# A pre-norm decoder layer on one core: small vectors and the last batch's outputs handled by TensorE, some GpSimd work on VectorE, and new instruction orders

**Trace summary.** The page is one execution under the profiler, slowest core; times in us unless marked ns, Lnnn a source line. Parts: engine busy times, 40 slices in busy tenths (PEclk is TensorE's granted clock), DMA queues, the critical chain, the costliest instruction groups (busy, mean ns, idle before and its releaser), DMA issues.

```text
span 610.5 us, 13557 instructions
## 1 busy us (share of the span) xinstructions
PE 537.2 (88%) x4327; PEld 445.3 (73%) x4327; DVE 421.0 (69%) x923; ACT 337.4 (55%) x684; POOL 275.4 (45%) x320
## 2 busy tenths in 40 slices
PE   6398997999899898979898989989898899798996
PEld 6385766787778677777777778777778686576785
DVE  4178685968877595969686886959594969573230
ACT  3251465757484656666574838485665657454511
POOL 5036113445444536453553535363645554425353
PEclk9699999999999899999999999999998999999999
DMA  4546636372737456463736465565656463611300
GB/s 123 103 89 105 89 80 124 90 129 69 150 59 171 68 115 124 104 136 87 123 80 134 73 128 106 110 126 97 122 107 121 109 98 85 117 43 58 96 23 18
DMA packets 74473, 60.88 MB, mean 100 GB/s; under 512 B 16032, under 2 KB 72384, under 8 KB 74432
## 3 DMA queue, kind: packets, MB, share of 16 engines
q1 hardware_dynamic: 74432, 60.36, 48.7%
HBM read 17.57 MB, written 12.85 MB: 50 GB/s over the span
## 4 chain that ended last, share of the span: by engine, by line
PE 44%; DMA 18%; DVE 14%; SPq 10%; issue 7%; POOL 4%; ACT 3%; POOLq 0%; DVEq 0%; ACTq 0%
PE work L890 11%; PE tailb L890 8%; PE score L1007 7%; PE max L995 6%; PE outb L1022 6%; DVE mx L1174 6%; DMA hden<-o_dram 4%; DMA QX<-QS 3%; DMA QX<-mxT 3%; DMA o_dram<-OU 3%; SPq L485 3%; PE work L898 2%; DMA cin<-in_ctx 2%; DMA OR<-r_dram 2%; DVE h L1122 2%
## 5 line engine op out<-in xcount | busy, mean ns | idle before, releaser
L1174 DVE TENSOR_REDUCE mx<-max 128x2 f32<-128x512 f32 x256 | 167.0, 682 | 14.3 <-PE max L995 12.2
L789 ACT ACTIVATE E<-score 128x512 f32<-128x512 f32 x256 | 144.7, 597 | 45.1 <-PE score L1007 42.0
L995 PE MATMUL max<-KX,QX 128*128 128x512 f32 x256 | 103.8, 441 | 12.1 <-DVE mx L1174 4.3
L1007 PE MATMUL score<-QX,KX 128*128 128x256 f32 x512 | 97.3, 294 | 18.6 <-DMA QX<-mxT 12.4
L1007 PEld LDWEIGHTS score<-QX,KX 128*128 128x128 f32 x512 | 78.0, 191 | 32.7 <-ACT E L789 13.3
L995 PEld LDWEIGHTS max<-KX,QX 128*128 128x128 f32 x256 | 45.5, 189 | 40.7 <-DVE mx L1174 23.7
L1022 PE MATMUL outb<-E,VX 128*32 128x256 f32 x1024 | 66.8, 387 | 0.0
L664 POOL TENSOR_TENSOR OD<-OD,OR 128x256 f32<-128x256 f32 x32 | 23.4, 732 | 70.9 <-DMA OR<-r_dram 46.5
L688 POOL TENSOR_TENSOR step<-act 128x512 f32<-128x512 f32 x16 | 16.6, 1041 | 63.1 <-ACT act L821 63.1
L1022 PEld LDWEIGHTS outb<-E,VX 128*32 128x32 f32 x1024 | 27.8, 110 | 23.2 <-issue 5.2
L1144 DVE TENSOR_REDUCE nmax<-work 128x2 f32<-128x512 f32 x15 | 10.4, 691 | 45.8 <-PE work L890 45.8
(11 more groups left out here) (159 smaller groups left out, 1177.6 us busy)
## 6 DMA issues: line engine op xcount, KB each, us to landing
KX<-KS SPq DMA_DIRECT2D x96, 128.0 KB, 4.1
QX<-QS SPq DMA_DIRECT2D x96, 128.0 KB, 4.7
o_dram<-OU SPq DMA_DIRECT2D x32, 256.0 KB, 2.2
xin<-in_x SPq DMA_DIRECT2D x16, 256.0 KB, 2.8
x1b_late<-x1b SPq DMA_DIRECT2D x16, 256.0 KB, 3.3
OD<-o_dram SPq DMA_DIRECT2D x32, 128.0 KB
OR<-r_dram SPq DMA_DIRECT2D x32, 128.0 KB
out<-ff SPq DMA_DIRECT2D x16, 256.0 KB, 4.1
```

Source lines behind the costliest of these rows:

```text
L789: act_e.activation(E[:, h % PB, :], scoreb[h % 2][:, :], ACT.Exp, scale=HEAD_SCALE).then_inc(exp_done, 1)
L995: ins = pe.matmul(max_bank(name)[:, :], QX[n][:, i, tile(t)], KX[n][:, i:H:HB, :], start=True, stop=True)
L1007: ins = pe.matmul(scoreb[h % 2][:, T * t:T * (t + 1)], KX[n][:, h, tile(t)], QX[n][:, h % HB, :], start=True, stop=True)
L1174: dve.tensor_reduce(mx[:, t, i:H:HB], max_bank(name)[:, :].rearrange("p (h k) -> p h k", h=2), AX.X, ALU.max).then_inc(max_taken, 1)
```

**Old kernel.**

| what | value |
|---|---|
| measured, median of 3 | 617.0 us |
| profiled execution, its own time | 612.25 us |
| profiled execution, span | 610.5 us |
| mean granted TensorE clock | 0.979 |
| PE busy | 537.2 us (88%) |
| DVE busy | 421.0 us (69%) |
| ACT busy | 337.4 us (55%) |
| POOL busy | 275.4 us (45%) |
| chain that ended last | PE 44%, DMA 18%, DVE 14%, issue queue of SP 10% |

**Computes.**

```python
# per batch: x is [256, 256], ctx is [256, 128]
h = layernorm(x)
q, k, v = h @ W_query, h @ W_key, h @ W_value
x = x + softmax(q @ k.T / 16, over keys) @ v
h = layernorm(x)                       # cross-attention, 16 heads of 16
qh, kh, vh = h @ Wq + bq, ctx @ Wk + bk, ctx @ Wv + bv
x = x + concat_heads(softmax(qh @ kh.T / 4) @ vh) @ Wo + bo
h = layernorm(x)                       # feed-forward
prev = h shifted by one token, zero at the first
r = sigmoid((mu_r * h + (1 - mu_r) * prev) @ W_r)
kk = relu((mu_k * h + (1 - mu_k) * prev) @ W_k) ** 2
out = x + r * (kk @ W_v)
```

**Patch.** Four things are changed in the code, and every list of pieces is new.

1. The six small vectors are each fetched as one row. ScalarE reorders two of them; products with a row or an element of ones turn four into columns and spread two over the partitions; VectorE copies them out of PSUM. The old bias detour over DRAM is gone.
2. For the last batch, head outputs and sums aren't written to DRAM: `pick` multiplies them by a selection matrix into the layout of `proj`, and VectorE takes reciprocals and multiplies.
3. In the drain, the GpSimd steps of the last batch, and of the one before it from `step` on, are VectorE pieces; the square of the key is a ScalarE piece for the two. The last batch's `gate` product has a bank of its own (`scoreb[0]`) and comes after `key`.
4. The pad of the second key buffer is a VectorE memset ahead of its list; `q_stack1.0` is issued by ScalarE.

```diff
 # sync
-                elif name == "bias":
-                    for n, a in enumerate((bk, bq)):
-                        for t in range(ND):
-                            sp.dma_start(bias_dram[n, P * t:P * (t + 1)].rearrange("(d b) -> d b", d=DK),
-                                         a[P * t:P * (t + 1)].rearrange("(b d) -> d b", b=HB),
-                                         allow_slow_non_contiguous=True).then_inc(bias_written, 16)
-                elif name == "mu":
-                    for t, a in ((mur_c, mu_r), (muk_c, mu_k)):
-                        sp.dma_start(t[:, :], a.rearrange("(t p) -> p t", p=P), allow_slow_non_contiguous=True)\
-                            .then_inc(loaded["small"], 16)
-                elif name == "bvo":
-                    for t, a in ((bv_r, bv), (bo_r, bo)):
-                        sp.dma_start(t[:, :], a.partition_broadcast(P)).then_inc(loaded["small"], 16)
...
+            def fetch_small():
+                for name, a in (("bk", bk), ("bq", bq), ("bv", bv), ("bo", bo), ("mur", mu_r), ("muk", mu_k)):
+                    sp.dma_start(line[name], a.unsqueeze(0)).then_inc(small_loaded, 16)
 # gpsimd
             def pad(n):
-                pool.memset(QX[n][:, :, :].bitcast(F32), 0.0)
-                pool.memset(KX[n][:, :, :].bitcast(F32), 0.0).then_inc(ready_pad, 1)
+                ins = pool.memset(QX[n][:, :, :].bitcast(F32), 0.0)
+                if n == 0:
+                    ins = pool.memset(KX[0][:, :, :].bitcast(F32), 0.0)
+                ins.then_inc(ready_pad, 1)
...
                 elif name == "v_lo":
-                    if in_loop(b):
-                        pool.wait_ge(LN[3]["s_h"], b - 2)
                     low_of(v_full, V, b, v_hi, v_split)
...
                 elif name == "mix_lo":
-                    if in_loop(b) and k == 0:
-                        pool.wait_ge(mix_ready[1], b + 1)
                     mix_low(b, k)
 # scalar
+            def key_square(b):
+                act_e.wait_ge(tail_taken, tail_uses("key", b))
+                act_e.wait_ge(act_lo, b)
+                act_e.activation(act2[:, :, :], act[:, :, :], ACT.Square).then_inc(act2_ready, 1)
+            def turn_biases():
+                act_e.wait_ge(small_loaded, 6 * 16)
+                act_e.activation(probs[0:1, :, :].rearrange("p a (t d b) -> p (a t) d b", b=HB, d=DK),
+                                 step[0:1, :, :].rearrange("p a (t b d) -> p (a t) d b", b=HB, d=DK), ACT.Copy)\
+                    .then_inc(small_turned, 1)
 # tensor
+            def small_products():
+                pe.wait_ge(small_turned, 1)
+                pe.wait_ge(small_loaded, 6 * 16)
+                pe.wait_ge(ones_set, 1)
+                for i, name in enumerate(("bk", "bq", "mur", "muk")):
+                    for t in range(ND):
+                        src = probs[0:1, i, :] if name in ("bk", "bq") else line[name]
+                        pe.matmul(maxb[0][:, ND * i + t:ND * i + t + 1], src[:, P * t:P * (t + 1)], ones[:, 0:1],
+                                  start=True, stop=True)
+                for i, name in enumerate(("bv", "bo")):
+                    ins = pe.matmul(maxb[1][:, D * i:D * (i + 1)], ones, line[name], start=True, stop=True)
+                ins.then_inc(small_filled, 1)
+            def pick(b, t):
+                pe.wait_ge(out_taken, 2 * b + t + 1)
+                pe.wait_ge(max_taken, max_uses("turn", b))
+                pe.wait_ge(chosen, 1)
+                for g in range(2):
+                    for i in range(2):
+                        ins = pe.matmul(maxb[t][64 * g:64 * (g + 1), T * i:T * (i + 1)],
+                                        probs[:, 0, 64 * i:64 * (i + 1)], OU[:, 2 * t + g, :], start=True, stop=True)
+                ins.then_inc(picked[t], 1)
 # vector
+            def pick_reciprocals(b, t):
+                dve.wait_ge(picked[t], 1)
+                dve.wait_ge(cat_ready[t], b)
+                dve.reciprocal(OR[:, t, :], maxb[t][:, T:2 * T]).then_inc(pick_inverse[t], 1)
+            def pick_divide(b, t):
+                ...
+                dve.tensor_tensor(OD[:, t, :], maxb[t][:, 0:T], OR[:, t, :], ALU.mult).then_inc(cat_ready[t], 1)
+            def divide_low(b, t): ...      # as the functions of GpSimd, on VectorE
+            def token_step(b): ...
+            def mix_low(b, n): ...
+            def key_low(b): ...
+            def last_sum(b): ...
...
+            dve.memset(KX[1][:, :, :].bitcast(F32), 0.0).then_inc(padded, 1)
             run(dve, "vector", piece)
```

The start of the fill and the end of the drain:

```diff
 FILL sync
-        fetch0.0 fetch1.0 fetch4.0 load_x.0 fetch2.0 load_x.1 load_c.0 fetch3.0 fetch7.0 fetch6.0 fetch10.0
+        fetch0.0 fetch1.0 smalls.0 load_x.0 load_c.0 fetch11.0 fetch10.0 fetch3.0 load_x.1 fetch4.0 fetch2.0
...
 DRAIN tensor
-        ... warm13.13 value.13 head0.15 head1.15
-        warm3.15 head2.15 head3.15 head4.15 head5.15 weigh0.15 head6.15 head7.15 proj.14 head8.15 head9.15
-        weigh1.15 head10.15 head11.15 warm4.15 head12.15 head13.15 head14.15 h3T.14 head15.15 weigh2.15
-        weigh3.15 warm23.14 gate.14 warm6.14 key.14 warm23.14 value.14 warm20.15 proj.15 warm27.15 h3T.15
-        warm33.15 gate.15 warm6.15 key.15 warm23.15 value.15
+        ... gate.13 turn.15 warm3.13 key.13 warm8.15 head0.15 head1.15 warm3.15 head2.15
+        warm4.13 value.13 head3.15 head4.15 warm3.15 head5.15 proj.14 head6.15 head7.15 warm3.15 head8.15
+        head9.15 weigh0.15 weigh1.15 h3T.14 head10.15 head11.15 pick0.15 head12.15 weigh2.15 head13.15 gate.14
+        head14.15 head15.15 key.14 weigh3.15 warm3.15 pick1.15 value.14 warm8.15 proj.15 warm27.15 h3T.15
+        warm26.15 key.15 gate.15 warm9.15 value.15
```

The loop's lists for PE and GpSimd (those of the other engines are new in the same way):

```diff
 ORDER gpsimd
-        step@5 mix_lo0@5 mix_lo1@5 rstd2@2 act_sq@5 act_lo@5 divide0@4 last_sum@5 divide1@4 cat_lo0@4 cat_lo1@4
-        res_bias@2 values@2 rstd1@0 rstd3@4 v_lo@1
+        mix_lo0@5 rstd2@2 mix_lo1@5 act_sq@5 act_lo@5 divide0@4 divide1@4 cat_lo0@4 cat_lo1@4 last_sum@5
+        values@2 res_bias@2 rstd3@4 rstd1@0 v_lo@1 step@4
 ORDER tensor
-        head13@3 max5@2 out@1 head14@3 head15@3 max6@2 weigh2@3 weigh3@3 max7@2 max8@2 gate@4 max9@2 max10@2
-        h2T@1 max11@2 key@4 max12@2 max13@2 qT@1 max14@2 max15@2 turn@2 hT@0 value@4 ctxT@0 gT@0 head0@2 head1@2
-        v@0 head2@2 head3@2 t@0 head4@2 head5@2 proj@3 head6@2 kT@0 head7@2 weigh0@2 max0@1 head8@2 pT@0 max1@1
-        head9@2 weigh1@2 h3T@3 head10@2 max2@1 max3@1 head11@2 vx@0 max4@1 head12@2
+        max5@2 head13@3 out@1 head14@3 max6@2 head15@3 weigh2@3 weigh3@3 max7@2 max8@2 gate@4 max9@2 max10@2
+        max11@2 h2T@1 max12@2 key@4 max13@2 max14@2 qT@1 max15@2 turn@2 hT@0 value@4 ctxT@0 gT@0 head0@2 head1@2
+        v@0 head2@2 head3@2 t@0 head4@2 head5@2 proj@3 head6@2 kT@0 head7@2 max0@1 weigh0@2 max1@1 head8@2 pT@0
+        head9@2 weigh1@2 head10@2 h3T@3 max2@1 max3@1 head11@2 vx@0 max4@1 head12@2
```

More of the change, by code:

```diff
@@ L59 @@
[L59 to L63, removed]
@@ L74 @@
-    "scalar": """
[L75 to L95, removed]
@@ L96 @@
-    "tensor": """
[L97 to L120, removed]
-        head9.5 weigh1.5 h3T.4 max2.6 head10.5 max3.6 head11.5 vx.7 max4.6 head12.5""",
@@ new lines @@
+        rec_read1.0 o_write0.1 load_c.5 den_read0.1 k_stack1.3 q_zero.3 o_write1.1 load_x.5 rec_write0.1
+        val_read0.1 den_read1.1 k_stack0.3 val_read1.1 rec_read0.1 rec_write1.1 rec_read1.1 q_stack1.3
+        q_stack0.3 rows.2 load_c.6 res_late.2 o_write0.2 store.0 val_read0.2 load_x.6 den_read0.2 q_zero.4
+        o_write1.2 k_stack1.4 rec_write0.2 den_read1.2 k_stack0.4 q_stack0.4 rec_write1.2 q_stack1.4 rec_read1.2
+        rec_read0.2 rows.3 val_read1.2 o_write0.3 den_read0.3 res_late.3 k_stack1.5 rec_write0.3 o_write1.3
@@ new lines @@
+        k_stack0.5 res_late.4 den_read1.3 store.1 load_x.7 rec_read0.3 rows.4 val_read1.3 rec_write1.3
+        q_stack1.5 rec_read1.3 val_read0.3 q_stack0.5 q_zero.5 res_late.5 o_write0.4 den_read0.4 store.2
+        load_c.7""",
+    "gpsimd": """
+        pad0.0 rstd1.0 rstd1.1 pad1.0 v_lo.0 res_bias.0 values.0 rstd2.0 rstd1.2 v_lo.1 rstd2.1 rstd1.3
+        res_bias.1 values.1 v_lo.2 res_bias.2 rstd2.2 values.2 divide0.0 divide1.0 cat_lo0.0 cat_lo1.0 rstd1.4
+        v_lo.3 rstd3.0 step.0 rstd2.3 mix_lo0.0 mix_lo1.0 act_sq.0 act_lo.0 divide1.1 divide0.1 cat_lo1.1
+        cat_lo0.1 last_sum.0 values.3 res_bias.3 rstd3.1 v_lo.4 step.1 mix_lo0.1 rstd1.5 rstd2.4 values.4
+        mix_lo1.1 act_sq.1 act_lo.1 res_bias.4 divide0.2 cat_lo0.2 divide1.2 cat_lo1.2 last_sum.1 rstd3.2 v_lo.5
+        step.2 mix_lo1.2 mix_lo0.2 rstd2.5 rstd1.6 act_sq.2 act_lo.2 divide1.3 divide0.3 cat_lo1.3 cat_lo0.3
+        last_sum.2 values.5 res_bias.5 v_lo.6 rstd3.3 rstd1.7 step.3""",
@@ L175 @@
+        max_take7@2 max_take8@2""",
 }
@@ new lines @@
+        k_stack1.14 q_zero.14 o_write1.12 k_stack0.14 den_read1.12 rec_write0.12 val_read1.12 val_read0.12
```

(104 more changed lines are left out.)

268 lines of the change are left out of this document (161 added, 107 removed).

**Forecast.** It took the fill as bound by an 11.1 us wait for the first context load, the loop by PE (busy 184 of 200 us), the drain by one serial chain: 617 - 6 - 10 + 1 = 602 us, between 594 and 610.

**After the run.** Slower: a run takes 2.3% more time than it did.

The changed kernel takes 633.4 us (627.3 to 635.8, 4 runs) where the kernel before took 617.0 us beside it (614.6 to 620.2, 4 runs). The ratio is 1.0233, with a 95% interval of 1.0185 to 1.0281: slower by 2.3%. The ratios and intervals here are estimates over fast runs alone, so they differ a little from the quotient of the two medians (1.027 here). Its profiled execution took 631.7 us, with a span of 628.5 us against 610.5.

What follows compares the result with a forecast made beforehand.

Steps and rivals of the forecast that it cites:

- the loop term: Loop: new order shifts a few pieces by one place, PE has little idle time; 0 us, 4 us either way.
- The fill: Fill: context load issued early and small vectors as six plain rows gain 6 of the 11.1 us wait.
- The drain: Drain, one serial chain: 10 us gained up to and behind the last projection.
- Its second half: Drain behind the last projection: four steps moved to DVE give 2.2 us, key not waiting for gate 2.3.
- The first half: Drain before the last projection: without the DRAM round trip it starts near 580 instead of 585.7, 5.5 us earlier.
- The rival: Loop order: PE waits 1.3 us longer in about 13 steady batches, 17 us lost, 619 us; slower by over 0.5%: 0.05.
- the gains of 16 us: Fill and drain: the forecast gains of 6 us and 10 us taken together.
- a lower clock: Whole kernel: 1 us lost to a lower clock where dummy products were cut.

**Why the prediction was wrong.**

The forecast was 602 us, between 594 and 610; the measured time is 633.4 us, 2.3% above the 617.0 of the kernel before instead of 2.4% below.

The main cause of the measured outcome is the new set of loop orders, together with the two waits taken from GpSimd. With all the mechanisms of the change but the old orders from batch 0's maxima to the end of the loop, the kernel took 1.0010 times the time before (0.9964 to 1.0056); with the new loop orders put into that kernel and the two waits taken out it took 1.0208 times (1.0126 to 1.0290), and its eight loop periods grew from 269.9 to 284.2 us.

Point by point:

- **The step that failed: the loop term, "the new order shifts a few pieces by one place ... I count 0, with 4 us either way".** The loop lost 15.7 us in the trace: 283.7 instead of 268.0 us in eight periods, 6.0 of them in the first and 1.4 in each of the others. It was priced by TensorE's busy share (184 of 200 us), as if a busy engine had little to lose. But the period is set by a ring: from the first maxima of a batch to the last head outputs of the batch before, over DRAM and back, and on to the query rows, whose landing lets the next maxima begin. A piece that one engine gets late on this ring is paid in every period. In the changed kernel the way from the first maxima to the last head outputs took 11.8 instead of 10.1 us, and the way back 22.8 us as before. The range of 4 us either way had no row behind it.
- **One way in which such an order costs time.** With only GpSimd's new loop order, and without its two waits, the old loop grew from 269.9 to 282.1 us in eight periods, and the kernel took 1.0176 times the time before (1.0076 to 1.0277). In each period two GpSimd low parts of 1.3 to 1.4 us met VectorE steps whose inputs all lie in SBUF: a pair took 1.9 us instead of 0.87, while maxima read from PSUM kept their 0.68 us. The chain of waits goes through both stretched pairs; the reciprocals of the softmax sums came 10.2 instead of 8.7 us behind the last head outputs, and the next maxima 24.4 instead of 22.8 us behind them. No run took the stretches alone out of this kernel. The Trainium skill says this of such a pair ("SBUF — State Buffer", section "Who interferes with whom"): a VectorE instruction with two SBUF inputs contends with a GpSimd instruction that reads SBUF, and the port pair they share is an exclusive lock. The trace agrees: 1.89 us where it met the 1.30 us of GpSimd, 0.87 where it didn't. By the two timelines, one of the two meetings came from a removed wait, which had held the low part back until the VectorE pair was through; the other from the new order, which released a normalisation ahead of the second low part. In the changed kernel itself the pairs of one normalisation step, `h`, took 1.7 to 1.8 us, one beside that same second low part and one beside the low part of the self-attention's values. There the loss sat in another place: its way from the first maxima to the last head outputs grew, and its way back did not.
- **That is not all of the loop's loss.** With only the new orders of TensorE, ScalarE and VectorE the kernel took 1.0604 times (1.0517 to 1.0690), although none of these pairs was stretched; the way from the first maxima to the last head outputs took 11.7 instead of 10.05 us. The DMA queue's new order alone changed nothing (1.0009, 0.9971 to 1.0047). The parts don't add up: in eight periods GpSimd's part cost 12 us, that of the three engines 32, the queue's none, and all together 14. Orders are fitted to one another. For one, VectorE's new order with the queue's old one had VectorE wait 1.3 to 1.6 us in each period for softmax sums from DRAM, which it didn't in the changed kernel. Inside the changed kernel, holding GpSimd back took 4.0 us from the eight periods and nothing measurable from the time (1.0236, 1.0186 to 1.0285), and putting TensorE's order back didn't make it faster (1.0313, 1.0240 to 1.0386). Both together brought the way from the first maxima to the last head outputs from 11.8 to 10.6 us, but the way back grew from 22.8 to 24.4, and the kernel took 1.0408 times (1.0348 to 1.0467). Which pieces of the orders do it stays open. The 1.0 us of weighted sums put behind the first maxima is one candidate, which no run moved alone.
- **The fill: 6 us forecast, 4.0 gained, then 7.4 lost.** The 11.1 us wait for the first context load did go. The first maxima began at 49.4 instead of 53.4 us, and so they did within 0.4 us in eight of the nine traces with the new start (52.5 in the ninth): the term's mechanism was right and its size 2 us too large. Not all of it lasts. The maxima of batch 1 were through at 92.3 instead of 96.3 us in the changed kernel, but anywhere from 91.9 to 97.3 us in the nine traces, the latest ones at the lowest clocks (0.87 to 0.93 up to there, against 0.96). Between batches 1 and 4, which the prediction passed over, the new orders lost 7.4 us in the trace, 104.2 against 96.8; with the old orders there it was 97.3. In the measured times this share is not separated from noise.
- **The drain: 10 us forecast, about 1 gained.** With only the drain changed the kernel took 1.0025 times the time before (0.9989 to 1.0061). Its second half was sized right: from the last projection to the end 24.8 us became 20.2 in the changed kernel, 4.6 less where 4.5 was said. The first half failed, "the last projection should start near 580, 5.5 us earlier". In the changed kernel the way from the last head outputs to the last projection did fall from 14.0 to 5.3 us. But `value` of batch 13 and `gate` and `key` of batch 14, with dummy products, now stand among or right behind the scores of batch 15 and ahead of its last weighted sums, so that the last head outputs came 24.0 us behind the last maxima transfer instead of 16.2. Saved 8.7, lost 7.8: the projection came 29.9 instead of 30.8 us behind that transfer. And from batch 12 to 15 the new orders lost another 4.4 us (4.7 with only the drain changed). The reciprocal of a full 128x256 tile costs 1.75 us on this chain twice, where 128x16 took 0.24.
- **The other side was named, and too cheaply.** The rival, "PE waits 1.3 us longer in each of about 13 steady batches", had a time of 619 us, and being slower at all a chance of 0.05. The loop's usual periods grew by 1.6 us (33.1 to 34.7), near that size; its first one grew by 6.0, and the gains of 16 us that the 619 us counted on measured 5.2.
- **The clock.** The mean granted clock fell from 0.979 to 0.970; at two levels, 1.2 and 2.4 GHz, that is some 26 us of the span at the lower one before (2 x 0.021 x 610.5) and 38 us after (2 x 0.030 x 628.5). In the fill one of them, at 118 to 124 us, followed a stretch in which TensorE was busy 4.5 of 6 us. The prediction counted 1 us for a lower clock, for another reason, the dummy products cut in the drain. How many of the 18.0 us go back to the clock, no run separates.
